# Argument masks once per bank and pair, one batch of scores left unsplit in 32 bits, and a new order of queues, in an mLSTM cross attention with a routed LoRA FFN on eight cores

### What does this kernel compute?

```python
# 32 sequences, 128 tokens, D=512, 16 heads of 32; FFN 2048 wide, 8 experts of rank 8, top 2
q = layernorm(x); k = v = ctx
ig = concat(q, k, v) @ Wi + bi;  fg = concat(q, k, v) @ Wf + bf
log_f_cum = cumsum(log_sigmoid(fg))                    # per head, over tokens
log_D = tril(log_f_cum[s] - log_f_cum[t]) + ig[t]      # -inf above the diagonal
m = max_t(log_D);  D = exp(log_D - m)
C = (q_h @ k_h.T / sqrt(32)) * D
h = (C / (max(|sum_t C|, exp(-m)) + 1e-6)) @ v_h
x = x + tanh(g_xattn) * head_norm(h) * ln_scale
n = layernorm(x)
top 2 of softmax(n @ W_r.T + b_r)
base1 = n @ W1.T + b1;  u1 = n @ A1.T
for k in (0, 1):                                       # the two chosen experts
    h_k = gelu_tanh(base1 + 2 * (u1 masked to expert k) @ B1)
    y_k = h_k @ W2.T + b2 + 2 * (h_k @ A2.T masked to expert k) @ B2
    res += weight_k * y_k
out = x + tanh(g_ffn) * res
```

### What does the change do?

Four things are changed.

- `exponents`: the mask is written into each of the two argument banks only once per pair (r = 0 and 1). For r of 2 and above nothing is restarted: what the bank holds for head group r - 2 is turned into the argument of r by adding the difference of the two, through new selection columns (`head_of[:, 2:4]`, made once by four small DVE operations).
- For the first pair's second batch (m = 0, r = 4 to 7; `WHOLE`) the weighted scores are not split. `products` multiplies the 32-bit scores with 32-bit values, one matmul where there were three. The values are kept in space that b1w takes later, and their low half, `c_high` and `low_part` of these four groups drop out.
- The lists of ACT, DVE and PE, and the orders in which weights are split, are new. Loads keep their order. The number of `warm` matmuls on PE stays 39.
- Waits follow from these.

The `BIASED` branch is empty and makes no instruction. The diff, functions whole, of the long lists the part up to the first FFN steps:

```diff
@@ -112,7 +113,7 @@
         earlier = sb("earlier", [P, NE, NE], BF16)
         mhalf = sb("mhalf", [P, HB])
         euler = sb("euler", [P, 2 * NE + 2])
-        head_of = sb("head_of", [H3, 2, HB], BF16)
+        head_of = sb("head_of", [H3, 4, HB], BF16)
         later = sb("later", [H3, 2])
         centre = sb("centre", [P, P], F16)
         minus = sb("minus", [P, P], F16)
@@ -196,7 +197,7 @@
         part_d, arg_p, arg_a = cnt("part_d", 5), cnt("arg_p", 8), cnt("arg_a", 8)
 
         qk_p, c_d, c_hi = cnt("qk_p", 8), cnt("c_d", 8), cnt("c_hi", 8)
-        c_lo = either("c_lo", [(m, r) for m in range(NP) for r in range(8)])
+        c_lo = either("c_lo", [(m, r) for m in range(NP) for r in range(8) if m > 0 or r // 4 not in WHOLE])
         av_p, av_s = cnt("av_p", 4), cnt("av_s", 4)
 
         po_d = [cnt(f"po_d{b}", 7) for b in range(2)]
@@ -221,7 +222,8 @@
         xo_d = cnt("xo_d", 3)
 
         block = ctx.enter_context(nc.Block())
-        NINIT = 15
+        NINIT = 15 + len(WHOLE)
+        BIASED = ()
         o1 = FC * R64
         o2 = o1 + DC * AC
         NQ = FF // 4
...
 
-        ORDER = ["up0a", "a1", "up0b", "b1a", "b2w", "b1b", "a2", "up1b", "up1a", "down0a", "down0b", "up2b", "up2a",
-                 "down1a", "down1b", "up3a", "up3b", "down2a", "down2b", "down3a", "down3b"]
-        HIGH = ["down0a", "up0a", "a1", "up0b", "up1a", "a2", "b1a", "b2w", "down0b", "b1b", "up1b", "down1a",
-                "down1b", "up2b", "up2a", "up3a", "up3b", "down2b", "down2a", "down3a", "down3b"]
+        ORDER = ["up0a", "down0b", "a1", "down0a", "up0b", "up1b", "b1a", "b1b", "a2", "up1a", "up2b", "up2a",
+                 "down1a", "up3a", "down1b", "up3b", "down2a", "down2b", "b2w", "down3a", "down3b"]
+        HIGH = ["up0a", "down0a", "a2", "down0b", "up2b", "a1", "up0b", "b1a", "up1b", "b1b", "up1a", "up3b", "up2a",
+                "down1a", "up3a", "down1b", "b2w", "down2a", "down3a", "down2b", "down3b"]
         POOL_HIGH = []
         assert sorted(ORDER) == sorted(PARTS) == sorted(HIGH + POOL_HIGH)
 
@@ -288,6 +290,21 @@
         def ring_decay(r):
 
             return decay[:, r // 4].rearrange("p (c q) s -> p q c s", q=4)[:, r % 4]
+
+        wide_values = [b1w[b][:, 0:2 * NH * (DH + 1)].bitcast(F32).rearrange("p (h e) -> p h e", h=NH) for b in range(2)]
+
+        def whole(m, r):
+
+            return m == 0 and r // 4 in WHOLE
+
+        SPLIT = [(m, r) for m in range(NP) for r in range(8) if not whole(m, r)]
+
+        def high_scores(m, r):
+            return c_hi.sem, SPLIT.index((m, r)) + 1
+
+        def low_values(n, b):
+            mine = [(m, a) for m in range(NP) for a in range(2) if not (m == 0 and a in WHOLE)]
+            return vc_l.sem, mine.index((n, b)) + 1
 
         def arg_bank(r):
             return Y[r % 2]
@@ -384,7 +401,9 @@
                 for part, v in ((vaug[0], 1.0), (vaug[1], 0.0)):
                     pool.memset(part[:, :, :, DH:DH + 1], v).then_inc(c_pool.sem, 1)
                 pool.memset(earlier[:, :, :], 1.0).then_inc(c_pool.sem, 1)
-                pool.wait_ge(c_pool.sem, 9)
+                for b in WHOLE:
+                    pool.memset(wide_values[b][:, :, DH:DH + 1], 1.0).then_inc(c_pool.sem, 1)
+                pool.wait_ge(c_pool.sem, 9 + len(WHOLE))
                 pool.affine_select(out=ident[:, :], in_=ident[:, :], compare_op=ALU.not_equal, fill=1.0, base=0,
                                    pattern=[[-1, P]], channel_multiplier=1).then_inc(c_pool.sem, 1)
                 pool.affine_select(out=ntri[:, :], in_=ntri[:, :], compare_op=ALU.is_ge, fill=0.0, base=0,
@@ -450,9 +469,9 @@
             centring()
             scaled_sums(0, 0)
             scaled_sums(0, 1)
-            scaled_sums(1, 0)
             head_rstd(1, 0)
             scaled_sums(1, 1)
+            scaled_sums(1, 0)
             head_rstd(1, 1)
             rstd(1, 1, 0)
             rstd(1, 1, 1)
@@ -538,15 +557,21 @@
                 act.wait_ge(arg_p.sem, arg_p.at(m, r + 1))
                 if m > 0:
                     act.wait_ge(c_d.sem, c_d.at(m - 1, r + 1))
-                act.activation(ring_decay(r), arg_bank(r)[:, :].rearrange("p (c s) -> p c s", c=4), ACT.Exp)\
-                    .then_inc(arg_a.sem, 1)
+                arg = arg_bank(r)[:, :].rearrange("p (c s) -> p c s", c=4)
+                if m in BIASED:
+                    for c in range(4):
+                        h = NH * (r // 4) + 4 * c + r % 4
+                        last = act.activation(ring_decay(r)[:, c], arg[:, c], ACT.Exp, bias=acol[:, 0, h:h + 1])
+                else:
+                    last = act.activation(ring_decay(r), arg, ACT.Exp)
+                last.then_inc(arg_a.sem, 1)
 
             def c_high(m, r):
                 act.wait_ge(c_d.sem, c_d.at(m, r + 1))
-                if r >= 4:
-                    act.wait_ge(av_p.sem, av_p.at(m, r // 2 - 1))
-                elif m > 0:
-                    act.wait_ge(av_p.sem, av_p.at(m - 1, r // 2 + 3))
+                earlier_users = [(a, k) for a, k in SPLIT if (a, k) < (m, r) and k % 4 == r % 4]
+                if earlier_users:
+                    a, k = earlier_users[-1]
+                    act.wait_ge(av_p.sem, av_p.at(a, k // 2 + 1))
                 act.activation(Cs[0][:, r % 4], Ct[:, r % 4], ACT.Copy).then_inc(c_hi.sem, 1)
 
             def weights(name):
@@ -567,7 +592,8 @@
                 act.wait_ge(vc_p.sem, vc_p.at(n, b + 1))
                 if n > 0:
                     act.wait_ge(av_p.sem, av_p.at(n - 1, 4))
-                act.activation(vaug[0][:, b, :, 0:DH], heads(H[b][:, :]), ACT.Copy).then_inc(vc_h.sem, 1)
+                dst = wide_values[b] if n == 0 and b in WHOLE else vaug[0][:, b]
+                act.activation(dst[:, :, 0:DH], heads(H[b][:, :]), ACT.Copy).then_inc(vc_h.sem, 1)
 
             def query(n, b):
                 act.wait_ge(of1.sem, of1.at(0, b + 1))
...
@@ -649,143 +675,139 @@
                 act.activation(z2s[:, :, :].rearrange("p a b -> p (a b)"),
                                R[0][:, 0:2 * R64].bitcast(F16)[:, 0:T], ACT.Copy).then_inc(z2_s.sem, 1)
 
+            gate_loads()
             table("exp_and_others")
-            gate_loads()
             query_high(0, 0)
             key_high(0)
             query_high(0, 1)
-            value_high(0, 0)
             tanh_gates()
             table("natural_log_exp_and_others")
+            weights("up0a")
+            rstd(1, 0, 0)
             softplus(0)
+            rstd(1, 0, 1)
+            value_high(0, 0)
             value_high(0, 1)
             turned(0)
             weights("down0a")
-            rstd(1, 0, 0)
-            rstd(1, 0, 1)
-            weights("up0a")
-            em_exp(0)
             query(1, 0)
+            weights("a2")
+            query(1, 1)
             decay_exp(0, 0)
             decay_exp(0, 1)
+            decay_exp(0, 2)
             c_high(0, 0)
-            decay_exp(0, 2)
+            decay_exp(0, 3)
             c_high(0, 1)
-            decay_exp(0, 3)
+            decay_exp(0, 4)
+            em_exp(0)
             c_high(0, 2)
-            decay_exp(0, 4)
             decay_exp(0, 5)
             c_high(0, 3)
             evacuate(0, 0)
-            query(1, 1)
-            c_high(0, 4)
-            c_high(0, 5)
+            key_high(1)
+            evacuate(0, 1)
             decay_exp(0, 6)
-            evacuate(0, 1)
+            squares(0, 0)
+            query_high(1, 0)
             decay_exp(0, 7)
...
@@ -864,14 +886,17 @@
                 dve.wait_ge(arg_a.sem, arg_a.at(m, r + 1))
                 if m > 0 or r >= 4:
                     prior = divmod(8 * m + r - 4, 8)
-                    dve.wait_ge(c_hi.sem, c_hi.at(prior[0], prior[1] + 1))
-                    dve.wait_ge(*c_lo.done(*prior))
+                    if whole(*prior):
+                        dve.wait_ge(av_p.sem, av_p.at(prior[0], prior[1] // 2 + 1))
+                    else:
+                        dve.wait_ge(*high_scores(*prior))
+                        dve.wait_ge(*c_lo.done(*prior))
                 stt(Ct[:, r % 4], score_bank(m, r)[:, :].rearrange("p (c s) -> p c s", c=4), SC, ring_decay(r),
                     ALU.mult, ALU.mult).then_inc(c_d.sem, 1)
 
             def low_part(m, r):
                 dve.wait_ge(c_d.sem, c_d.at(m, r + 1))
-                dve.wait_ge(c_hi.sem, c_hi.at(m, r + 1))
+                dve.wait_ge(*high_scores(m, r))
                 tt(Cs[1][:, r % 4], Ct[:, r % 4], Cs[0][:, r % 4], ALU.subtract).then_inc(c_lo.sem(m, r), 1)
 
             def floor(m):
@@ -997,7 +1022,10 @@
             def remainder(n, i):
                 dve.wait_ge(part_d.sem, part_d.at(n, 2 * i + 1))
                 if n > 0 and i == 0:
-                    dve.wait_ge(*c_lo.done(n - 1, 4))
+                    if whole(n - 1, 4):
+                        dve.wait_ge(av_p.sem, av_p.at(n - 1, 3))
+                    else:
+                        dve.wait_ge(*c_lo.done(n - 1, 4))
```

(270 more changed lines are left out.)

414 lines of the change are left out of this document (185 added, 229 removed).

### What did one profiled run look like?

One profiled execution on the slowest core, in us unless ns is written; L12 is line 12 of the kernel. 1 busy time (PEld: TensorE's weight loads), 2 busy tenths in 40 slices (PEclk: granted clock), 3 DMA queues, 4 the chain that ended last, 5 costly groups with the idle time before them and its releaser, 6 DMA issues.

```text
span 177.6 us, 4294 instructions; the slowest of 8 cores (174.8 to 177.6 us)
## 1 busy us (share of the span) xinstructions
PE 158.1 (89%) x1723; PEld 110.0 (62%) x1723; DVE 134.1 (76%) x294; ACT 109.0 (61%) x217; POOL 26.1 (15%) x40
## 2 busy tenths in 40 slices
PE   0069989958799999999999999999999999999981
PEld 0046457746476887867857757867777667575540
DVE  1257999999999999999999988973665442644843
ACT  2034699999999899757694668425543452446400
POOL 5060000230000000030656320480000000000000
PEclk9999999988999999999999999999999999999999
DMA  3999999039200500000600500000030000000003
GB/s 68 266 299 340 172 315 328 23 20 353 104 4 20 220 2 4 0 4 0 240 0 17 221 4 0 6 0 0 0 122 0 0 4 0 0 4 0 0 0 118
DMA packets 4610, 14.54 MB, mean 82 GB/s; under 512 B 752, under 2 KB 880, under 8 KB 4464
## 3 DMA queue, kind: packets, MB, share of 16 engines
q1 hardware_dynamic: 4448, 14.06, 24.6%
q10 hardware_dynamic: 144, 0.23, 0.9%
HBM read 13.24 MB, written 1.05 MB: 80 GB/s over the span
## 4 chain that ended last, share of the span: by engine, by line
PE 75%; DVE 9%; ACT 7%; DMA 4%; issue 2%; DVEq 1%; POOL 0%; ACTq 0%
PE hid L1504 32%; PE y L1504 27%; PE u_lora L1504 8%; DMA xin<-in_x 4%; PE ring L1504 3%; PE gates_av L1504 2%; ACT C_h L550 2%; ACT decay L541 2%; DVE kT_l L1163 1%; PE ring L1647 1%; DVE x L919 1%; DVE x L923 1%; DVE bn L929 1%; PE ring L1638 1%; DVE st L900 1%
## 5 line engine op out<-in xcount | busy, mean ns | idle before, releaser
L1504 PE MATMUL y<-w_h,gvs 128*128 128x512 f16 x128 | 42.9, 379 | 0.0
L476 ACT ACTIVATE hid<-hid,b1s 128x256 f32<-128x256 f32 x64 | 26.7, 470 | 19.6 <-PE hid L1504 14.1
L1504 PE MATMUL hid<-xT_h,w_h 128*128 128x256 f16 x128 | 34.9, 273 | 0.0
L1504 PE MATMUL hid<-xT_h,w_l 128*128 128x256 f16 x128 | 34.9, 273 | 0.0
L1504 PE MATMUL hid<-xT_l,w_h 128*128 128x256 f16 x128 | 34.9, 272 | 0.0
L1504 PE MATMUL u_lora<-a,gvs 128*128 128x128 f16 (+1 forms) x256 | 31.7, 206 | 0.0
L1504 PEld LDWEIGHTS u_lora<-a,gvs 128*128 128x128 f16 x256 | 18.8, 98 | 10.6 <-issue 2.3
L1504 PE MATMUL y<-w_l,gvs 128*128 128x512 f16 x64 | 24.3, 379 | 0.0
L499 ACT ACTIVATE gvs<-hid 128x512 f16<-128x512 f32 x16 | 10.1, 631 | 15.1 <-DVE hid L843 8.0
L1504 PEld LDWEIGHTS y<-w_h,gvs 128*128 128x128 f16 x128 | 12.5, 98 | 10.2
L843 DVE TENSOR_TENSOR hid<-hid,rb 128x512 f32<-128x512 f32 x16 | 11.0, 686 | 10.3 <-ACT hid L476 10.3
(11 more groups left out here) (224 smaller groups left out, 352.6 us busy)
## 6 DMA issues: line engine op xcount, KB each, us to landing
stage<-in_w2t SPq DMA_DIRECT2D x4, 512.0 KB, 3.7
kvin<-in_ctx_T SPq DMA_DIRECT2D x2, 512.0 KB, 7.1
hid<-in_w1t SPq DMA_DIRECT2D x2, 512.0 KB, 12.3
gvs<-in_w1t SPq DMA_DIRECT2D x2, 512.0 KB, 8.6
stage<-in_b1lo SPq DMA_DIRECT2D x1, 1024.0 KB, 13.9
kvin<-in_w1t SPq DMA_DIRECT2D x2, 512.0 KB, 5.7
kvin<-in_w2t SPq DMA_DIRECT2D x2, 512.0 KB, 3.6
xoo<-in_small SPq DMA_DIRECT2D x1, 912.0 KB, 14.2
```

Source lines behind the costliest of these rows:

```text
L476: act.activation(hid[:, int(second), i % 2, k * T:(k + 1) * T], H[i % 2][:, k * T:(k + 1) * T], ACT.Gelu_apprx_tanh, bias=b1s[:, 2 * i + k ...
L1504: return pe.matmul(out_, l, r, start=start, stop=stop, skip_group_check=True)
```

### How fast was the old version?

| | |
|---|---|
| time, median of 3 runs | 178.55 us (177.78 to 178.84) |
| span of the profiled execution, slowest of 8 cores | 177.6 us (the cores: 174.8 to 177.6) |
| busy: PE, PEld | 158.1 us (89%), 110.0 us (62%) |
| busy: DVE, ACT, POOL | 134.1 us (76%), 109.0 us (61%), 26.1 us (15%) |
| chain that ended last | PE 75%, DVE 9%, ACT 7%, DMA 4%, issue 2% |

### What happened to the run time?

The kernel now needs 1.0% more time.

The changed kernel took 182.18 us, median of 5 runs (180.33 to 183.37), against 178.55 us (177.78 to 178.84); the ratio is 1.0101, with an interval of 1.0062 to 1.0140. The ratio leaves out three executions in which one die was held back (182.2 to 183.4 us) and rests on the other two, 180.33 and 180.36 us; by it the time is about 180.4 us. The forecast was 175.0 us.

A forecast was written before the change was run, and what follows sets the result against it. PE, without idle gap from 49 to 165 us, was taken as the bound, with full DVE and ACT setting its start. 178.55 - 2.5 (earlier start) - 1.3 (masks) = 174.75, stated as 175.0 us, range 173.0 to 177.9.

The forecast's parts named there:

- PE has no idle gap behind the router: From 49 to 165 us PE has no idle gap, so this stretch can only begin earlier or hold less work.
- this full stretch, from the router to the end, begins 2.5 us earlier: The stretch where PE is full, 49 to 165 us before the change, was expected to begin 2.5 us earlier.
- The products: Front, on PE: sixteen 32-bit matmuls, about 0.11 us each, some 1.7 us against 1.2 us, where PE has room.
- The relief: Ahead of the full stretch: DVE loses 3.0 us of low parts, ACT four high parts of similar length.
- The new lists: Ahead of the router: b2 scaling, two more weight splits on DVE, up0b before the logits; 1 us against the gain.
- The earlier gates: On PE, gates stand ahead of the centred values, their wait over about 1 us earlier; half of it counted.
- six masks leave the full stretch and save 1.3 us: Second pair, inside PE's full stretch: six masks at 0.22 us each leave, saving 1.3 us.
- the reordering in the full stretch: Other reordering inside PE's full stretch changes no work and was given nothing.
- The rival named for a slower time: Two DVE weight splits before the logits, 2.3 us, delay the router: about 180.5 us; slower by over 1% 0.08.

### Why was the prediction wrong?

The main cause of the outcome: the way from the first mask matmul to the first matmul of the router, which was to become shorter, became longer, from 24.8 us on every core to 26.4 to 30.4 us. Two parts of the change each do this by themselves, the 32-bit products and the new call lists. Four kernels with the new masks and the unsplit batch show it, as ratios to the time before:

| | call lists of before | new call lists |
|---|---|---|
| 32-bit products | 1.0076 | 1.0101 (the changed kernel) |
| products cut to one 16-bit pass | 0.9956 | 1.0122 |

With the lists of before the 32-bit products cost 1.2%, and all that leaving the batch unsplit gives back is 0.4%, by which the kernel with cheap products is below the one with masks alone (0.9993). With cheap products the new lists cost 1.7%, of which 1.3% stays when three early uses of loads are moved away (1.0086). The two cover each other: taking away either one alone leaves a kernel that is slower than before, and only without both is it faster. With the early uses moved away in both, cheap products were again worth 1.2% (1.0205 to 1.0086).

Step by step:

- That PE has no idle gap behind the router, so that this stretch "can only begin earlier or hold less work": right. The changed kernel's way from the router to the end is 1.5 us shorter (127.9 against 129.4 us), and it still ends later, as the router comes later: on the slowest core at 50.6 us against 48.1 us.
- That this full stretch, from the router to the end, begins 2.5 us earlier: this is the step that failed, in size and in sign. It begins 1.6 to 5.6 us later behind the first mask, and on the slowest core 2.5 us later. Its terms:
  - The products. They were taken to fit into PE's idle time, at 0.11 us for each of sixteen matmuls, from the rows of 32-bit transposes. Each of these products is two MATMUL rows, so eight of them are sixteen rows and take 1.75 us from start to start at full clock, where the split ones took 0.61 us; there are two such groups, 3.5 us for 1.2 us. And the room was not where they stand: PE's idle time comes behind them, where it waits for ACT to split the second pair's query, and ACT gets to that only behind the evacuation of each product. In the kernel before, core 6 (timeline of PE):

```profile
37.22 0.39 PE L1504 MATMUL ring<-qT_h,minus 128*128 128x512 f16 x1 [0.99 <-ACT qT_h L596]
38.71 0.21 PE L1504 MATMUL gates_av<-wg_h,qT_h 128*128 128x32 f16 x1 [1.11 <-ACT qT_l L586]
```

  - The relief. DVE's 3.0 us were counted in full, with ACT's four high parts beside them. With the products cheap and the lists of before the way from mask to router became 0.9 us shorter than with masks alone (23.8 against 24.7 us), and part of that is PE's own, so the relief was worth at most 0.9 us. Here two full engines did not give their whole busy time back.
  - The new lists. They were charged with 1 us ahead of the router. With cheap products they lengthen the way by 2.7 us on cores without a wait for a load (26.4 to 26.5 against 23.8 us).
  - The earlier gates. They are earlier: DVE read them at 15.97 us on core 6, against 17.76 us. But the softplus behind them waited on ACT for the split of up0a, which waited 3.0 us for its load; the first mask came at 23.27 us, against 23.29 us. Whether this term's half microsecond was won on other cores isn't shown: averaged over the cores the first mask came at 21.3 us, against 21.8 us before, but with masks alone, where the gates stand as before, at 21.1 us. The kernel before has no wait of ACT or DVE for a load between 12 and 45 us on any core; the changed one has one of 0.7 to 3.0 us on every core, and on cores 3, 5 and 7 another of 1.3 to 2.1 us, of DVE for b2, behind the first mask. On these three cores the way from mask to router took 28.6 to 30.4 us.
- That six masks leave the full stretch and save 1.3 us: the price of one was right, 0.22 us; the saving was not. With masks alone the stretch lost 0.4 us. PE then waited for exponentials of ACT, 0.22 and 0.35 us in two places; where the remaining 0.3 us went isn't shown.
- That the reordering in the full stretch gets nothing: it gets something, the lists of before with the new masks took 129.1 us from the router to the end, the new lists 127.9 us. Part of this is work of the second pair moved ahead of the router, so it isn't all a gain.
- The rival named for a slower time, PE dry in front of the first LoRA products because of two more weight splits on DVE, did not happen: the timeline of PE shows no wait from the router up to there, on any core. That its 180.5 us lie so near to the measured time is chance; the time was lost ahead of the router.

What else differs is the spread over the cores. Before, cores whose PE clock fell to half for one stretch and one whose clock never fell all took 24.8 us: DVE and ACT were the pace. With 32-bit products in the chain the clock counts: on core 1 of the changed kernel, which had one long stretch at 1.2 GHz (granted clock 0.50 from 35 to 40 us and 0.59 from 40 to 45 us), the last product took 3.61 us and the front 28.8 us; on core 0 (0.70 and 0.96) they took 1.97 us and 26.4 us. The clock also fell more: its mean over the cores is 0.978, against 0.990 before, and it is 0.976 with the new lists and cheap products, against 0.992 with the lists of before and cheap products. So the new lists lower the clock, and the 32-bit products do so less (0.984 with the lists of before); why they do isn't shown. With the products in the chain a low clock is dear. Both kernels need 175.8 us on core 0. The loss is on the other cores, and the slowest counts. On these, what the clock cost and what the loads cost can't be parted fully: with the three early uses moved, no wait for a weight beyond 0.3 us was left in that stretch, but two cores at a low clock still took 30.1 us, and the ratio was 1.0205; moving the scaling of b2 alone gave 1.0205 too, as a2's split then met its load, for 2.5 us. Averaged over the cores the spans of these two are 177.5 and 177.4 us, against 177.2 us of the changed kernel, whose 1.0101 rests on two executions: that moving the uses made it slower isn't shown, and neither is a gain.

Not settled is what in the new order makes the 2.7 us. With cheap products and the loads out of the way the front was 26.5 us and the end 1.1 us shorter than with the lists of before; the ratios were 1.0086 and 0.9956. That the third evacuation stands behind the head norm, and the first transpose of the normed tokens behind the second batch's statistics, was only read, not tried. The price of the new lists is also not exact: the 1.0122 has an interval 1.4% wide. With all scores split in the new lists the kernel took 1.0247, but the calls put back stood in places that these lists were not written for, so this isn't their price.

### What carries over to other kernels?

Work taken off two full engines is worth what the chain through them loses (here at most 0.9 us for 3.0 us), and a dearer instruction on a third engine with idle time is not free when the chain runs through it: look at what waits for its result. Price a 32-bit matmul from rows of the same kind, with two real operands, and count its rows. Where a change has two parts, cross them: here each hid the price of the other. When calls are reordered, compare each first use of a load with its landing on all cores, as the slowest core counts and landings differ from core to core and run to run.

### What did the runs show of the hardware?

- A product of 128x128 by 33 columns in 32 bits is two rows each of weight load and matmul, 0.22 us from start to start at full clock; in 16 bits eight of them take 0.20 us, 25 ns each. The Trainium skill, TensorE: Matmul & The Clock Gate, section "Wait — 56ns, not 53.3ns?", puts the floor from start to start at about 25 ns however few the columns are; the 16-bit rows agree. The Trainium skill, FP8 and Floating Point Precision, section "TensorE Precision Notes", says that true FP32 makes four passes; four at that floor would be 0.10 us, an estimate, and the measured 0.22 us is twice that. The rows of the weight loads differ in the same way, 192 ns each in 32 bits and 96 ns in 16, and in 32 bits the loads are busy for 3.7 us, as long as both groups take; so they may set the pace, but no run tests it. Weight loads of core 0, changed kernel (busy us, mean ns):

```profile
L1534 PEld LDWEIGHTS gates_av<-b1w_l,Ct 128*128 128x128 f32 x32 | 3.7, 192 | 1.2 <-ACT u L506 1.2
L1534 PEld LDWEIGHTS gates_av<-vaug_h,C_h 128*128 128x128 f16 x48 | 1.8, 96 | 0.7 <-issue 0.2
```

- Two of DVE's tiny operations on 16 columns took about six times their usual 0.18 us. In both cases GpSimd ran a multiplication of two SBUF operands, to whose end they lasted (33.79 and 40.65 us, against 33.84 and 40.67 us). DVE and GpSimd of core 6, changed kernel (timeline):

```profile
32.67 1.17 DVE L911 SCALAR_TENSOR_TENSOR st<-u 128x16 f32<-128x16 f32 x1
...
39.63 1.04 DVE L915 SCALAR_TENSOR_TENSOR st<-st,emt 128x16 f32<-128x16 f32 x1
...
32.36 1.43 POOL L449 TENSOR_TENSOR x<-u,lnsg 128x512 f32<-128x512 f32 x1 [21.28 <-ACT u L506]
39.46 1.19 POOL L449 TENSOR_TENSOR x<-u,lnsg 128x512 f32<-128x512 f32 x1 [5.67 <-ACT u L506]
```

  The first of them stands in the chain shown under the result. The Trainium skill, SBUF — State Buffer, section "Who interferes with whom", says that a DVE instruction with two SBUF inputs contends with a GpSimd instruction that reads SBUF, and calls the port pair that they share an exclusive lock; the rows agree.
